# Second attention core: scores written four units ahead into three PSUM banks, turned tiles in three banks

### Which function is being tuned?

```python
    def _L1_attn_ref(x, Wqkv, bqkv, Wout, bout, rel_pos_bias):
        ...
        scores = jnp.einsum('bhqd,bhkd->bhqk', q, k) * scale
        pos = jnp.arange(S)
        rel = jnp.clip(pos[:, None] - pos[None, :] + (MAX_LEN - 1), 0, 2 * MAX_LEN - 2)
        scores = scores + rel_pos_bias[rel][None, None]
        probs = jax.nn.softmax(scores, axis=-1)
        out = jnp.einsum('bhqk,bhkd->bhqd', probs, v)
```

### Which lines change?

Scores are issued four units ahead in place of three, and rotate over three PSUM banks in place of two. The turned tiles rotate over three banks in place of four. A score now waits until the unit three before it was lowered, and a turn until the unit three before it was copied out. The four slots in SBUF stay.

```diff
     SLOTS = 4
+    BANKS = 3
+    LEAD = 4
...
-        ps_s = [st.ps(f"s{i}", [P, SEQ]) for i in range(2)]
-        ps_t = [st.ps(f"t{i}", [P, SEQ]) for i in range(SLOTS)]
+        ps_s = [st.ps(f"s{i}", [P, SEQ]) for i in range(BANKS)]
+        ps_t = [st.ps(f"t{i}", [P, SEQ]) for i in range(BANKS)]
...
-                    if n >= 2:
-                        pe.wait_ge(lowered, count(n - 1))
-                    nc.tensor.matmul(ps_s[n % 2][:, 0:width[i]], q[b % 2][:, h, i * P:(i + 1) * P],
+                    if n >= BANKS:
+                        pe.wait_ge(lowered, count(n - BANKS + 1))
+                    nc.tensor.matmul(ps_s[n % BANKS][:, 0:width[i]], q[b % 2][:, h, i * P:(i + 1) * P],
                                      k[b % 2][:, h, 0:width[i]], start=True, stop=True).then_inc(scored, 1)
 
                 def turn(n):
                     i, slot = unit(n)[2], n % SLOTS
                     pe.wait_ge(exped, count(n + 1))
-                    if n >= SLOTS:
-                        pe.wait_ge(copied(n - SLOTS), count((n - SLOTS) // 2 + 1))
+                    if n >= BANKS:
+                        pe.wait_ge(copied(n - BANKS), count((n - BANKS) // 2 + 1))
                     for kt in range(width[i] // P):
-                        last = nc.tensor.transpose(ps_t[slot][:, kt * P:(kt + 1) * P],
+                        last = nc.tensor.transpose(ps_t[n % BANKS][:, kt * P:(kt + 1) * P],
                                                    prob[:, slot, kt * P:(kt + 1) * P], ident[:])
...
-                for n in range(3):
+                for n in range(LEAD):
                     score(n)
                 for n in range(UNITS):
                     turn(n)
-                    if n + 3 < UNITS:
-                        score(n + 3)
+                    if n + LEAD < UNITS:
+                        score(n + LEAD)
```

More of the change, by code:

```diff
@@ L1090, in copy_out @@
                         act.wait_ge(mixed, count(n // 4 - 1))
-                    nc.scalar.activation(prob_t[:, n // 4 % 2, n % 4, 0:width[i]], ps_t[slot][:, 0:width[i]], ACT.Copy
+                    nc.scalar.activation(prob_t[:, n // 4 % 2, n % 4, 0:width[i]], ps_t[n % BANKS][:, 0:width[i]], ACT.Copy
                                          ).then_inc(act_copied, 1)
@@ L1127, in lower @@
                     nc.vector.tensor_tensor_reduce(
-                        neg[:, slot, 0:width[i]], ps_s[n % 2][:, 0:width[i]], neg_bias[:, lo:lo + width[i]],
+                        neg[:, slot, 0:width[i]], ps_s[n % BANKS][:, 0:width[i]], neg_bias[:, lo:lo + width[i]],
                         1.0, BIG, ALU.add, ALU.min, row_min[:, slot:slot + 1]).then_inc(lowered, 1)
@@ L1135, in copy_out @@
                         dve.wait_ge(mixed, count(n // 4 - 1))
-                    nc.vector.tensor_copy(prob_t[:, n // 4 % 2, n % 4, 0:width[i]], ps_t[slot][:, 0:width[i]]
+                    nc.vector.tensor_copy(prob_t[:, n // 4 % 2, n % 4, 0:width[i]], ps_t[n % BANKS][:, 0:width[i]]
                                           ).then_inc(dve_copied, 1)
```

### What did one profiled run look like?

How to read it: one execution, slowest core, us unless ns; L and a number is a source line. 1 busy time by engine, 2 the same in 40 slices (tenths; PEclk the granted TensorE clock), 3 DMA queues, 4 the chain that set the end, 5 groups by cost and what they waited for, 6 DMA issues and landing times. The chain is left out here.

```text
span 1317.6 us, 24159 instructions
## 1 busy us (share of the span) xinstructions
PE 1015.6 (77%) x8166; PEld 741.8 (56%) x8167; DVE 685.9 (52%) x1929; ACT 601.1 (46%) x1114; POOL 218.8 (17%) x321
## 2 busy tenths in 40 slices
PE   0004738888836299999999456799999998699998
PEld 0003713333436299999999446577777776354554
DVE  2448557777284511111111195888988895723432
ACT  2444316666501033323232234799999995312221
POOL 5002005433320122222222020300000000200000
PEclk9999959999975599999999779899999999799999
DMA  8981965310171265555545329704040002000000
GB/s 343 426 332 46 295 185 141 78 50 2 7 283 64 81 216 181 179 187 173 191 169 190 144 86 297 205 2 97 2 97 2 2 2 58 1 0 16 16 17 16
DMA packets 79853, 160.73 MB, mean 122 GB/s; under 512 B 18956, under 2 KB 59476, under 8 KB 76436
## 3 DMA queue, kind: packets, MB, share of 16 engines
q1 hardware_dynamic: 75252, 147.27, 34.3%
q0 software_dynamic: 4512, 12.33, 2.8%
HBM read 124.90 MB, written 34.47 MB: 121 GB/s over the span
## 5 line engine op out<-in xcount | busy, mean ns | idle before, releaser
L1754 ACT ACTIVATE experts_h_t<-experts_ps_h,b1c 128x128 f32<-128x128 f32 x312 | 89.2, 368 | 227.3 <-PE experts_ps_h L1706 227.3
L1083 ACT ACTIVATE attn_core_prob<-attn_core_neg,attn_core_row_min 128x512 f32<-128x512 f32 x256 | 176.6, 721 | 24.8 <-DVE attn_core_row_min L1127 22.4
L1127 DVE CUSTOM_DVE_ANT_0 attn_core_neg<-attn_core_ps_s,neg_rel 128x512 f32<-128x512 f32 x256 | 168.6, 685 | 31.9 <-PE attn_core_ps_s L1027 31.9
L1036 PE MATMUL attn_core_ps_t<-ident,attn_core_prob 128*128 128x128 f32 x1024 | 162.1, 281 | 12.2 <-ACT attn_core_prob L1083 12.1
L1036 PEld LDWEIGHTS attn_core_ps_t<-ident,attn_core_prob 128*128 128x128 f32 x1024 | 117.7, 142 | 58.5 <-ACT attn_core_prob L1083 45.0
L1706 PEld LDWEIGHTS experts_ps_h<-experts_x_t,feed_w_of 128*128 128x128 f32 x1248 | 146.4, 193 | 2.5 <-issue 0.6
L1706 PE MATMUL experts_ps_h<-experts_x_t,feed_w_of 128*128 128x128 f32 x1248 | 146.7, 276 | 0.3 <-DVE experts_x_t L1774 0.3
L1717 PE MATMUL experts_ps_y<-w_all,experts_h_t 128*128 x624 | 141.0, 379 | 0.0
L921 DVE CUSTOM_DVE_ANT_0 attn_core_junk<-attn_core_ps_s,neg_causal 128x384 bf16<-128x384 f32 (+3 forms) x256 | 113.5, 486 | 42.2 <-PE attn_core_ps_s L796 41.1
L1717 PEld LDWEIGHTS experts_ps_y<-w_all,experts_h_t 128*128 128x128 f32 x624 | 115.6, 190 | 14.2
L877 ACT ACTIVATE attn_core_prob_t<-attn_core_ps_t 128x1024 f32<-128x1024 f32 (+1 forms) x96 | 83.9, 878 | 67.5 <-PE attn_core_ps_t L820 66.3
(11 more groups left out here) (237 smaller groups left out, 1586.5 us busy)
## 6 DMA issues: line engine op xcount, KB each, us to landing
feed_w_of<-in_L_ffn_w SPq DMA_DIRECT2D x39, 1024.0 KB, 4.8
embed_ring<-in_L_tok_weight SPq DMA_DIRECT2D x16, 2000.0 KB, 14.9
qk_scratch<-attn_qk_parts SPq DMA_DIRECT2D x32, 384.0 KB, 4.4
attn_q<-qk_scratch SPq DMA_DIRECT2D x6, 1536.0 KB, 9.4
attn_k<-qk_scratch SPq DMA_DIRECT2D x6, 1536.0 KB, 16.1
qk_scratch<-attn_qk_parts SPq DMA_DIRECT2D x32, 256.0 KB, 4.4
w_all<-in_L_ffn_w SPq DMA_DIRECT2D x8, 1024.0 KB, 10.7
qk_scratch<-attn_qk_parts SPq DMA_DIRECT2D x32, 128.0 KB, 5.0
```

Of the source, the lines that this page charges most:

```text
L1036: last = nc.tensor.transpose(ps_t[slot][:, kt * P:(kt + 1) * P], prob[:, slot, kt * P:(kt + 1) * P], ident[:])
L1083: nc.scalar.activation(prob[:, slot, 0:width[i]], neg[:, slot, 0:width[i]], ACT.Exp, bias=row_min[:, slot:slot + 1], scale=-1.0).then_inc( ...
L1127: nc.vector.tensor_tensor_reduce(neg[:, slot, 0:width[i]], ps_s[n % 2][:, 0:width[i]], neg_bias[:, lo:lo + width[i]], 1.0, BIG, ALU.add, A ...
L1754: last = nc.scalar.activation(h_t[:, s, m, :], ps_h[s][m // PER_BANK][:, m % PER_BANK, :], ACT.Relu, bias=b1c[:, bass.ds(e * HC + m, 1)])
```

### How fast was the old version?

| | |
|---|---|
| time, median of 3 runs | 1320.83 us (1320.68 to 1323.73) |
| the profiled execution | 1319.33 us, its span 1317.6 us |
| busy, whole span | PE 77%, PEld 56%, DVE 52%, ACT 46%, POOL 17% |
| first to last start of a score of this core | 828.9 to 1100.6 us |
| busy in 20 us of this core (960 to 980) | PE 19.07, PEld 13.96, DVE 17.71, ACT 18.25 |
| granted TensorE clock there | 1.00 |

### Faster or slower?

Faster: a run takes 1.7% less time than it did.

The changed kernel takes 1301.21 us (median of 6 runs, 1299.26 to 1302.41) against 1323.45 us (1320.68 to 1323.73) for the kernel before, run beside it: a ratio of 0.9834 with a 95% interval of 0.9821 to 0.9847, or 22 us less. The profiled execution took 1299.36 us, its span 1297.6 us, 20.0 us under the span before.

The account below looks back on a forecast made before the run. A wait loop bounded the second core, then TensorE's work: 0.39 x 48 plus about 0.07 x 16 is 20 us at most, counted as 15.5; 1320.8 - 15.5 is 1305.3 us, range 1300.5 to 1312.

Parts of the forecast that it names:

- no engine was full: Second attention core, 828.9 to about 1103 us: no engine full; VectorE waits 25.1 us in 240 for scores.
- a loop through three engines set the step: Second attention core: waits pass from VectorE to ScalarE to TensorE; about 0.39 us of each 4.24 us step is this wait.
- the score goes out ahead of the mix: TensorE, each four-unit step: a lead of four issues the soonest-wanted score ahead of the 1.01 us mix.
- the third bank adds no wait to a score: Score banks: after turn n the score waits for the same lowered unit as before, so no added wait.
- the third bank of turned tiles is enough: Turns wait for copy n - 3, expected in time; otherwise 128 even turns wait 0.2 us more, about 1346 us.
- TensorE would need 3.85 us for a step: Second core: TensorE's work alone sets 4.24 - 0.39 = 3.85 us a step, 0.44 us more in every fourth.
- the forecast's 48 steps: Second core: 48 steps were each to save 0.39 us of wait.
- each of 16 steps that turn back gives about 0.07 us: Second core: 16 steps, where turning back already hides most of the wait, were to save about 0.07 us each.
- ScalarE's chain of turn, copy, exponential and turn: ScalarE, between mixes: nearly fills three turns, so it was left part of the gain: 20 us at most, 15.5 counted.

### Why was the prediction right, and where it was off?

In this core TensorE turns (transposes) one tile of exponentials a unit, and once in a step of four units it mixes four turned tiles with the values. The turns are counted from the mix.

The main cause, outright: in the kernel before, the fourth turn of each step without a turning back came 0.39 us late, because the score it hangs on was issued behind the mix and one turn. From that first turn through score, lowering and exponential to the fourth turn took 2.42 us, and TensorE's own work in that time was 2.03 us. With the scores one unit earlier and a third bank to put them in, the step fell from 4.24 to 3.79 us, and the core from 266.9 to 245.5 us. It takes both halves: with the three banks alone the kernel took 1321.8 us and with the longer lead alone 1322.4 us, against 1322.8 us before, and with both 1301.2 against 1323.5 us. The other way, a lead of two made the kernel 71 us slower, in a single run.

Point by point:

- That no engine was full, and that a loop through three engines set the step: right. VectorE's wait for scores fell from 31.9 to 12.1 us, and that of TensorE's matmuls for the exponential from 12.1 to 0.4 us.
- That the score goes out ahead of the mix: the move is there, but it isn't what counts. With a lead of four and the mix put ahead of the score, the kernel took 1294.9 us, less than the change. There the score starts 1.01 us after the mix, where the one that the fourth turn hangs on started 1.50 us after it before: 0.49 us sooner, and 0.39 us were lacking. And moving just that one score ahead of the mix, with three and three banks, brought 8 of the 22 us; with the copies of the two engines exchanged besides, 20 us.
- That the third bank adds no wait to a score: right, and said too weakly, for it is half of the change. At a lead of four with two banks a score waits for one lowering later, and that made a loop of 4.21 us. The forecast didn't ask what the lead would do without the bank.
- That the third bank of turned tiles is enough: right. In the changed kernel no wait of a turn or its weight loads ends with a copy; 25.3 us of them end with the exponential, and 0.6 us with nothing that the profile shows. The banks alone, with one fewer for the turned tiles, cost nothing. The two halves of the exchange of banks weren't tried apart.
- That TensorE would need 3.85 us for a step: a little high, it was 3.79. The 4.24 us had 0.06 more in them: from the fourth turn to the mix it is 0.81 us where the turn had waited and is 0.66 us long, and 0.75 us where it had not and is 0.60 us long. This term was mis-sized: the saving for each such step was 0.45 us and not 0.39, or 21.6 us in place of 18.7 by the forecast's 48 steps (47 in the trace).
- That each of 16 steps that turn back gives about 0.07 us: no row gave this, and it didn't come. Such a step takes 4.31 us before and after, as the turning back already filled the wait.
- That part of the gain, 4.3 us of 20, would be given back to ScalarE's chain of turn, copy, exponential and turn: this failed. The chain is real, but it is 1.95 us where a kernel shows it bare (0.69 from turn to copy, 0.50 to the exponential, 0.76 to the turn), and the three turns from the mix to the fourth take 2.03 us, so it fits by 0.08 us. Where a score was taken out of that stretch, the chain did bind, and giving the copy to the other engine brought 12 us. It was right to name it and wrong to charge 4.3 us for it. Its pieces stood in the trace before: 0.69 us, 0.48 to 0.58 and 0.78 make 1.95 to 2.05 us, which is at most 0.02 us a step over the 2.03.

So the mechanism was right, and the saving too small: 15.5 us were forecast and 22.2 measured. The 2.9 us of the step and the 4.3 us of the chain, less the 1.1 us of the turning back, are 6.1 of the 6.7 us that were lacking. That the forecast time of 1305.3 us is only 4.1 us above the 1301.2 us measured is luck in part: the saving was subtracted from 1320.8 us, and beside the changed kernel the kernel before took 1323.45 us, 2.6 us more.

The Trainium skill's page "Perfetto Trace Analysis", section Optimization Strategy, says that the same gap repeating on the engine that should be saturated can mean that there isn't enough SBUF or PSUM for the next tile. This case agrees by half: with the longer lead and two banks for scores a wait for a bank kept the step at 4.21 us, and with a third it fell to 3.79, but the third bank alone left the gap (a step of 4.23 us). Whether two banks would do with some other order of mixes and scores wasn't tried.

### What carries over to other kernels?

A lead and its buffers are one quantity: ask of each write ahead which release it waits for, and change the two together, or a longer lead only moves the wait from the reader to the buffer. Find the loop that sets a step, measure it from the trace in one piece, and set it against the engine's own work between the same two instructions; what it exceeds that by is about the gain (0.39 us against 0.45 here), as long as no other loop is then the longest. Here no other was, and the gain ended at TensorE's own work, 3.79 us a step. A chain named as a risk should be priced in the same way before anything is taken off for it.

### What did the runs show of the hardware that I had not expected?

TensorE's matmul rows were 95% busy in the kernel before (19.07 of 20 us from 960 to 980), and yet its core could be made 8% shorter. The same stretch of the changed kernel (busy us and instructions of PE, PEld, DVE, ACT and POOL, the granted clock, the DMA share, GB/s):

```profile
960.00:980.00 20.00, 20.00 (x271) 15.52 (x270) 19.25 (x53) 18.94 (x34) 2.36 (x4) 1.00 0.36 83
```

The matmul rows could grow by 5% only, while the weight loads grew from 13.96 to 15.52 us and VectorE from 17.71 to 19.25 us. Over the core, where the work that took 258 us before takes 238 us now (8% more a microsecond), the weight loads went from 71% to 78% busy and the matmul rows from 96% to 100%. The Trainium skill's page "Perfetto Trace Analysis", section Identifying the Most-Contended Engine, says that matmul busy time isn't a good measure of headroom for TensorE, and names the share of peak FLOP/s and the busy share of weight loads in its place. The trace agrees on the first, and the weight loads did rise with the work; but at 78% no matmul of the changed kernel waited to speak of (0.6 us ahead of the turns), so that the other 22% can't be read as time to gain. The granted clock was 1.00 in both stretches.

The place of a mix among the scores has a price of its own. Between the fourth turn and the first turn of the next step, the changed kernel takes 0.75 + 1.01 = 1.76 us and the one with the mix ahead of the score 0.53 + 1.24 = 1.77 us, no difference; but the three turns behind take 2.03 us in the first, where a turn comes right behind the mix (0.66 us long), and 1.97 us in the second, where a score does (0.60 us long). A step that turns back is 0.13 us shorter too; why wasn't looked for.
